# Attention and mixture-of-experts block: an earlier store of the normed rows, a later wait for the stacks, and another order at both ends of the expert tiles

**Profiler page.** How to read it: one execution, slowest core, us unless ns; L and a number is a source line. 1 busy time by engine, 2 the same in 40 slices (tenths; PEclk the granted TensorE clock), 3 DMA queues, 4 the chain that set the end, 5 groups by cost and what they waited for, 6 DMA issues and landing times.

```text
span 647.9 us, 17503 instructions
## 1 busy us (share of the span) xinstructions
PE 598.1 (92%) x5565; PEld 430.7 (66%) x5566; DVE 388.4 (60%) x618; ACT 347.8 (54%) x890; POOL 323.4 (50%) x478
## 2 busy tenths in 40 slices
PE   5998869999999999999788999999999999999991
PEld 4753324444444444444367999999999999999980
DVE  4847759999999999998854333333333444333320
ACT  1653558888888888888523334434333334434330
POOL 5213546676677766777542253344344443334321
PEclk9998879999999999999899999999999999999996
DMA  6557863423243323334476122111211222122214
GB/s 206 196 157 256 282 183 100 115 66 115 80 131 86 105 82 108 97 98 124 147 250 224 23 43 40 32 32 32 40 32 33 40 40 40 32 32 32 31 18 146
DMA packets 56901, 63.72 MB, mean 98 GB/s; under 512 B 8376, under 2 KB 49032, under 8 KB 56720
## 3 DMA queue, kind: packets, MB, share of 16 engines
q1 hardware_dynamic: 44832, 50.53, 24.8%
q0 software_dynamic: 8704, 10.39, 9.7%
q10 hardware_dynamic: 3344, 2.54, 1.2%
HBM read 40.87 MB, written 24.32 MB: 101 GB/s over the span
## 4 chain that ended last, share of the span: by engine, by line
PE 71%; DVE 12%; DMA 5%; issue 4%; ACT 2%; POOL 2%; SPq 1%; DVEq 1%; POOLq 0%; ACTq 0%
PE pair L1510 31%; PE bank L1532 10%; DVE mx L1004 9%; PE bank L1378 7%; PE bank L1366 4%; PE bank L1325 4%; PE pair L1300 4%; PE pair L1306 2%; ACT shared L875 2%; PE bank L1387 2%; PE bank L1503 1%; DMA slot_rows<-pair_now,at_now 1%; DMA sums<-d_all,token_i 1%; DMA big<-mT 1%; PE bank L1337 1%
## 5 line engine op out<-in xcount | busy, mean ns | idle before, releaser
L1004 DVE TENSOR_REDUCE mx<-pair 128x4 f32<-128x512 f32 (+2 forms) x192 | 192.2, 1041 | 17.8 <-PE pair L1306 15.5
L875 ACT ACTIVATE shared<-bank 128x512 f32<-128x512 f32 (+2 forms) x384 | 180.6, 522 | 37.3 <-PE bank L1366 32.3
L934 ACT ACTIVATE d_all<-pair,b12T 128x128 f32<-128x128 f32 x312 | 89.3, 368 | 158.8 <-PE pair L1510 158.8
L756 POOL DMA_INDIRECT sums<-d_all,token_i x39 | 62.8, 1609 | 156.1 <-DVE d_all L1234 99.0
L711 POOL TENSOR_SCALAR_AFFINE_SELECT shared<-shared 128x512 f32<-128x512 f32 x128 | 82.0, 641 | 62.2 <-ACT shared L875 54.6
L1234 DVE SCALAR_TENSOR_TENSOR d_all<-vbuf,slot_sb,d_all 128x256 f32<-128x256 f32 x39 | 18.9, 485 | 120.0 <-ACT d_all L941 120.0
L1378 PE MATMUL bank<-shared,vbuf 128*32 128x512 f32 (+3 forms) x1024 | 90.3, 447 | 0.4 <-POOL shared L711 0.2
L1366 PE MATMUL bank<-big 50*128 50x256 bf16 (+3 forms) x512 | 68.1, 304 | 10.3 <-DMA big<-mT 5.5
L1532 PE MATMUL bank<-shared,d_all 128*128 x312 | 73.7, 380 | 1.4 <-ACT d_all L934 1.4
L1510 PE MATMUL pair<-d_all,x_all 128*128 128x128 f32 x640 | 74.7, 275 | 0.0
L1510 PEld LDWEIGHTS pair<-d_all,x_all 128*128 128x128 f32 x640 | 73.1, 192 | 0.1
(11 more groups left out here) (183 smaller groups left out, 747.6 us busy)
## 6 DMA issues: line engine op xcount, KB each, us to landing
big<-in_L_ffn_W SPq DMA_DIRECT2D x20, 512.0 KB, 3.7
big<-q_stack SPq DMA_DIRECT2D x64, 96.0 KB, 2.4
big<-k_stack SPq DMA_DIRECT2D x64, 96.0 KB, 2.4
shared<-in_L_ffn_W SPq DMA_DIRECT2D x8, 512.0 KB, 6.2
q_stack<-big SPq DMA_DIRECT2D x8, 384.0 KB, 3.3
k_stack<-big SPq DMA_DIRECT2D x8, 384.0 KB, 3.2
x_all<-in_L_attn_x SPq DMA_DIRECT2D x4, 512.0 KB, 9.1
q_stack<-big SPq DMA_DIRECT2D x8, 256.0 KB, 3.1
```

The costliest lines, as they stand in the source:

```text
L756: pool.indirect_dma_start(out=sums, out_offset=bass.IndirectOffsetOnAxis(ap=token_i[:, j:j + 1], axis=0), in_=ybuf[:, j % 2, :], in_offset ...
L875: act.activation(pt[kb][:, 2 * h + c0:2 * h + c0 + heads, :], src, ACT.Exp, scale=SCALE).then_inc(exp_done, 1)
L934: ins = act.activation(hT[layer][:, q, c, :], bank[2 * layer + q][:, c * P:(c + 1) * P], ACT.Gelu, bias=b12T[:, bass.ds((layer * NE + e) * ...
L1004: dve.tensor_reduce(top[:, :, c0:c0 + heads, t], src, X, ALU.max).then_inc(s_read, 1)
```

**Timings so far.**

| | us |
|---|---|
| three runs, median (lowest, highest) | 648.62 (647.71, 652.42) |
| the profiled execution: its time, its span | 649.88, 647.9 |
| TensorE busy | 598.1 (92%) |
| VectorE busy | 388.4 (60%) |
| ScalarE busy | 347.8 (54%) |
| GpSimd busy | 323.4 (50%) |
| store of xn_rows, 2048 KB: issue to landing | 9.5 |
| stack stores of 384 KB, issue to landing | 3.2 to 3.3 |

**Computes.**

```python
xn = layernorm(x)                                   # 2048 rows of 256
q1, k1, q2, k2, v = split(xn @ Wqkv)                # 16 heads, width 8, 8, 8, 8, 16
A1 = softmax(causal(q1 @ k1.T / sqrt(8))) @ v
A2 = softmax(causal(q2 @ k2.T / sqrt(8))) @ v
diff = A1 - lam * A2                                # lam from the four lambda vectors
diff = (1 - LAMBDA_INIT) * diff / sqrt(mean(diff**2) + EPS)
attn = diff @ Wproj
top2 = top_k(softmax(xn @ Wg + bg), 2)
for each expert e:                                  # H = 512
    h = gelu(xn @ W1[e] + b1[e]); h = gelu(h @ W2[e] + b2[e])
    ffn += weight(e, row) * (h @ W3[e] + b3[e])     # only where e is in the row's top two
out = x + attn + ffn
```

**Modification.** SyncE stores the normed rows in front of the fifth stack instead of after the last, and awaits all stacks only behind the maxima of the third unit (the second pass of its step), so the second unit's maxima and the fourth unit's load go ahead of that wait. At the loop's end the slot list is read before the last experts' W1 is loaded, and GpSimd does not await its last scatter. The projections use three PSUM banks in turn for the first nine tiles; the first two tiles' rows are turned and their first layer runs before the last four projections, and VectorE's copies are put into that order. At the end the third last tile's third layer comes before the last tile's first layer, and the last tile's second layer, gelu and third layer are interleaved by chunks of 128.

```diff
...
         w_ready = [sem("w1_ready"), sem("w2_ready")]
         b12T_ps = sem("b12T_ps")
         b12T_ready = sem("b12T_ready")
+        last_l_ps = sem("last_l_ps")
+        last_h_ready = sem("last_h_ready")
         y_ps = sem("y_ps")
         y_ready = sem("y_ready")
         y_biased = sem("y_biased")
...
                 return eng.tensor_tensor(d, d, r, ALU.mult)
             return eng.scalar_tensor_tensor(out=d, in0=d, scalar=c, in1=r, op0=ALU.mult, op1=ALU.mult)
 
+
+        PROJECT_BANK = 3 * (6, 5, 4) + (7, 6, 7, 6, 7, 6, 7)
+
         def project_bank(tt):
-            return bank[(6, 5 if tt < 8 else 7)[tt % 2]]
+            return bank[PROJECT_BANK[tt]]
 
         def row(v, j):
 
...
             sp.wait_ge(minus_in, 16 * 2)
             for u in range(3):
                 load(0, u)
+            sp.wait_ge(xn_ready, TT)
+            sp.dma_start(xn_rows[N:], xn_all[:, 0, :]).then_inc(xn_saved, 16)
+            sp.dma_start(xn_rows[0:N].rearrange("(t p) d -> p t d", p=P), xn_all).then_inc(xn_saved, 16)
             for n in range(FIRST, 11):
                 store(n)
             put_max(0, 0)
             for n in range(11, 4 * B):
                 store(n)
 
-            sp.wait_ge(xn_ready, TT)
-            sp.dma_start(xn_rows[N:], xn_all[:, 0, :]).then_inc(xn_saved, 16)
-            sp.dma_start(xn_rows[0:N].rearrange("(t p) d -> p t d", p=P), xn_all).then_inc(xn_saved, 16)
-            for k in range(4):
-                sp.wait_ge(stacked[k], 16 * 3 * B)
 
             def step(i, r, tail):
                 if not (tail and r == 3):
                     put_max(i + (r + 1) // 4, (r + 1) % 4)
+
+                if r == 1:
+                    for k in range(4):
+                        sp.wait_ge(stacked[k], 16 * 3 * B)
                 if not (tail and r > 0):
                     load(i + (r + 3) // 4, (r + 3) % 4)
                 load_weights(i, r)
...
 
 
 
+            for k in range(4):
+                sp.wait_ge(scattered[k], 16 * (UNITS // 4))
+            sp.dma_start(slot_sb[:, :, :], slot_rows.rearrange("(p j) c -> p j c", p=P)).then_inc(slots_in, 16)
             sp.wait_ge(exp_done, 2 * NG * UNITS + 3)
             sp.wait_ge(pv_done, KB * UNITS + KB)
             for e in range(NE - late_experts, NE):
                 sp.dma_start(w1v[:, e], W1[e].rearrange("(k p) n -> p k n", p=P)).then_inc(w1_late, 16)
-            for k in range(4):
-                sp.wait_ge(scattered[k], 16 * (UNITS // 4))
-            sp.dma_start(slot_sb[:, :, :], slot_rows.rearrange("(p j) c -> p j c", p=P)).then_inc(slots_in, 16)
 
             sp.wait_ge(gathered[1], 16)
             for e in range(FREE_EXPERT):
...
                                          ).then_inc(v_ready, 1)
                 if not (tail and r == 3):
                     next_slots(i + (r + 1) // 4, (r + 1) % 4)
-                pool.wait_ge(scattered[r], 16 * (i + 1))
+                    pool.wait_ge(scattered[r], 16 * (i + 1))
                 assert r < 3 or pr.n == STEPS_OF_4 - 2 * tail
 
             next_slots(0, 0)
...
             save_sums(0, sums_lo)
             act.dma_start(sums[N:], x_all[:, 0, :]).then_inc(sums_lo, 16)
             save_sums(1, sums_lo)
+            save_sums(2, sums_hi)
+
+            act.activation(table[:, :], ident[:, 0:1], ACT.Gelu)
             copy_dT(3, 2)
-            save_sums(2, sums_hi)
-
-            act.activation(table[:, :], ident[:, 0:1], ACT.Gelu)
-            save_sums(3, sums_hi)
 
             act.wait_ge(slots_in, 16)
             act.sem_inc(rows_free, 2)
...
             act.wait_ge(texp_ready, 1)
             gelu(0, 0, 0)
             gelu(0, 0, 1)
+            save_sums(3, sums_hi)
 
             def experts(i, pair, ahead):
+                if not ahead:
+                    e = expert_of(act, i, 0)
+                    for c in range(HC):
+                        act.wait_ge(last_l_ps, 2 * c // HC + 1)
+                        act.activation(hT[1][:, 0, c, :], bank[2 + 2 * c // HC][:, c * P:(c + 1) * P], ACT.Gelu,
+                                       bias=b12T[:, bass.ds((NE + e) * HC + c, 1)]).then_inc(last_h_ready, 1)
+                    rows_out(i, 0)
+                    return
                 for q in pair:
                     gelu(1, i, q)
                 for q in pair:
+                    if ahead == (0,) and q == 0:
+                        rows_out(i, q)
+                        gelu(0, i + 1, q)
+                        continue
                     if q in ahead:
                         gelu(0, i + 1, q)
                     rows_out(i, q)
...
             dve.tensor_tensor(rinv[:, last, :], rinv[:, last, :], rms[:, last, :], ALU.mult).then_inc(norms_ready, 1)
             dve.wait_ge(norms_ready, 1)
             scale_pair(dve, last, 0, 1.0).then_inc(scaled_last[0], 1)
-            for tt in range(6, 12):
-                add_projected(tt)
-
 
             def copy_xT(i, q):
                 dve.wait_ge(xT_ps, 2 * i + q + 1 + 2)
...
                 for q in pair:
                     add_bias(i, q, own[q])
 
+            add_projected(6)
             dve.wait_ge(w12_in, 16 * 3 * (UNITS // 4))
             dve.wait_ge(w1_late, 16 * late_experts)
             dve.wait_ge(texp_ready, 1)
             e = [expert_of(dve, 0, q) for q in range(2)]
+            copy_w(0, 0, e[0])
+            add_projected(7)
+            add_projected(8)
+            copy_w(0, 1, e[1])
+            for tt in range(9, 12):
+                add_projected(tt)
             for q in range(2):
-                copy_w(0, q, e[q])
+                copy_xT(0, q)
             dve.wait_ge(sums_lo, 16 * 3)
             copy_w(1, 0, e[0])
             add_projected(12)
...
             copy_w(1, 1, e[1])
             add_projected(14)
             add_projected(15)
-            for q in range(2):
-                copy_xT(0, q)
             dve.wait_ge(b3_in, 16)
             tile_loop(dve, experts)
 
...
                     pe.wait_ge(dT_early, KC * (b + 1))
                 else:
                     pe.wait_ge(dT_late, KC * (b - 1))
-                if tt >= 2:
-                    pe.wait_ge(proj_read, tt - 1)
-                if tt == 9:
+
+                if tt == 2:
+                    pe.wait_ge(b12T_ready, 1)
+                elif tt == 9:
                     pe.wait_ge(normed, UNITS + 1)
+                elif tt >= 3:
+                    pe.wait_ge(proj_read, max(m for m in range(tt) if PROJECT_BANK[m] == PROJECT_BANK[tt]) + 1)
                 for k in range(KC):
                     mm = pe.matmul(project_bank(tt)[:, 0:D], dT[b][:, k, t * P:(t + 1) * P],
                                    wproj_sb[:, k, :], start=(k == 0), stop=(k == KC - 1))
...
                 ahead = not (tail and r >= 2)
                 a, b, v = iter(range(NG)), iter(range(B_AHEAD, NG + B_AHEAD)), iter(range(KB))
 
-                turns = iter((None, 0, None, 1, None, None))
+                turns = iter((None, None, None, None, 0, 1))
                 for what in ORDER:
                     if what == "A" and tail and r == 3:
                         batch = next(turns)
...
                 e = expert_of(pe, i, q)
                 pe.wait_ge(h_ready[1], 2 * i + q + 1)
                 pe.wait_ge(y_ready, 2 * i + q + 1)
+                pe.wait_ge(w3_in, 16 * NE)
                 y = bank[6 + q][:, 0:D]
                 for k in range(HC):
                     mm = pe.matmul(y, hT[1][:, q, k, :], w3_sb[:, bass.ds((e * HC + k) * D, D)],
                                    start=(k == 0), stop=(k == HC - 1))
                 mm.then_inc(y_ps, 1)
 
+            pe.wait_ge(proj_read, 9)
+            turn_x(0, 0)
+            turn_x(0, 1)
             turn_differences(3)
+            layer1(0, 0)
+            layer1(0, 1)
             for tt in range(12, TT):
                 project(tt)
-            pe.wait_ge(b12T_ready, 1)
-            pe.wait_ge(proj_read, 8)
-            turn_x(0, 0)
-            turn_x(0, 1)
-            layer1(0, 0)
-            layer1(0, 1)
             pe.wait_ge(proj_read, TT)
-            pe.wait_ge(w3_in, 16 * NE)
             pe.wait_ge(texp_ready, 1)
 
+            def last_tile(i):
+
+
+                e = expert_of(pe, i, 0)
+                pe.wait_ge(h_ready[0], 2 * i + 1)
+                pe.wait_ge(w_ready[1], 2 * i + 1)
+                for c in range(HC):
+                    for k in range(HC):
+                        mm = pe.matmul(bank[2 + 2 * c // HC][:, c * P:(c + 1) * P], w2_now[0][:, k * H + c * P:k * H + (c + 1) * P],
+                                       hT[0][:, 0, k, :], start=(k == 0), stop=(k == HC - 1))
+                    if c % (HC // 2) == HC // 2 - 1:
+                        mm.then_inc(last_l_ps, 1)
+                pe.wait_ge(y_ready, 2 * i + 1)
+                pe.wait_ge(w3_in, 16 * NE)
+                for k in range(HC):
+                    pe.wait_ge(last_h_ready, k + 1)
```

(15 more changed lines are left out.)

**After the run.** Faster: a run takes 1.5% less time than it did.

The changed kernel took 639.70 us (median of 4 runs, 638.70 to 641.11) against 649.04 us of the kernel before beside it: a ratio of 0.9854, 95% interval 0.9832 to 0.9877, so 9.5 us less. The profiled execution took 640.52 us with a span of 638.6 us.

A forecast was written before the change was run, and what follows sets the result against it. The prediction took VectorE's row maxima to set the pace between 60 and 150 us, with about 13 us of stall there. It summed 648.6 - 9 - 2 - 1.8 = 635.8, shaded for new waits to 637 us, range 631 to 644.

The forecast's parts named there:

- largest term: Between 60 and 150 us: 9 us gained, out of about 13 us of VectorE stall, by moving the store and wait.
- the fourth unit's keys: Load issued behind the 2 MB store and the second unit's maxima, landing at 98.4 us; to land some 10 us earlier.
- The stacks behind the store: Stores of the fifth and later stacks slip by up to 3 us, mostly within the slack of four part buffers.
- its slower rival: The 2 MB store delays the stacks by 9.5 us, projections wait, only the maxima's 5 us return: 653 us; slower 0.04.
- The passage to the experts: Between the units and the expert tiles: slot list, skipped GpSimd wait and early first layers, net gain 2 us.
- one cost: In the passage, W1's last experts are issued about 4 us later, so VectorE may stand before them with projections behind.
- The end: Last tiles: the third last tile's third layer precedes the last tile's first layer, so scattered adds start earlier: 1.8 us.
- the other two: The terms besides the first: 2 us net in the passage to the experts and 1.8 us at the end.

**Why the forecast of about 637 us came near, with its largest term too large.**

The span of four profiled executions, cut at four instructions: the first shift of the norms on VectorE, ScalarE's copy of the last unit's values (the last copy of outT), the first expert tile's second layer, and the 37th tile's second layer (each row is a difference of starts read from the timelines, in us).

| stretch | before | only the early store and the later wait | all but these two | whole change |
|---|---|---|---|---|
| start to the norms | 308.67 | 301.99 | 305.94 | 300.80 |
| norms to the first second layer (the passage) | 42.64 | 42.94 | 39.74 | 42.92 |
| of it, up to the last copy of outT | 15.12 | 15.28 | 16.71 | 18.33 |
| of it, behind that copy | 27.52 | 27.66 | 23.03 | 24.59 |
| 36 expert tiles | 263.03 | 263.02 | 263.03 | 263.05 |
| 37th tile to the end | 33.56 | 33.65 | 31.79 | 31.83 |

**The main cause.** The gain of 9.5 us (ratio 0.9854) has two parts of about the same size. The early store of the normed rows and the later wait for the stacks ended TensorE's wait of 5.13 us for the second unit's maxima and, with nothing else changed, gave 5.5 us (0.9916, 0.9893 to 0.9940); the rest of the change without them gave 5.0 us (0.9923, 0.9896 to 0.9950), in its profiled execution 2.9 us in the passage to the experts and 1.8 us at the end of the tiles. Together the two parts make 10.5, which is within the interval of the whole.

**Where the stall was: right for the maxima, misread for the keys.** The prediction said that the second unit's maxima were held up by the 2 MB store of the normed rows, and the fourth unit's keys behind them, until 98.4 us. The maxima, forecast to land near 80 us, were there by 79.01 us, when TensorE used them. With the store alone moved, TensorE's idle time before the maxima fell from 5.13 to 2.22 us. With the wait alone moved it stayed at 5.14 and the time did not change (ratio 1.0, 0.9986 to 1.0014), because the maxima, issued 1.39 us earlier, still landed behind the 2 MB. With both, the step from the first unit's values to the second's shrank from 14.19 to 8.42 us and the kernel took 5.5 us less, against 11.02 us and 3.1 us less for the store alone. So the wait is worth something only once the store is out of the way. The keys that landed at 98.4 us, though, were the fifth unit's, issued at 95.14 us behind the third unit's maxima. The last of the fourth unit's was issued at 85.58 us, and TensorE began that unit at 90.50 us with no idle time ahead. After the change the fourth unit's keys landed at 82.41 us, and TensorE waited 1.19 us for them.

**How much of it: wrong by 3.5 us.** The prediction took 9 us here, out of 13 us by which VectorE was less busy between 60 and 150 us than in the steady part. That term measured 5.5 us. Busy time lost against the steady part isn't all stall of these two transfers: VectorE is short of work there also while the last query groups are still projected and split, and that remains (from 60 to 75 us it is busy 10.70 of 15 us after the change). Nor was VectorE the fullest engine of the steady part, as was said ahead of the prediction: from 200 to 300 us TensorE was busy 97.44 us and VectorE 94.22. The sum should have been taken from the distance of two units' values. Before, that was 14.19 us for the first pair and 8.12 for the second; the third pair was at 7.37 (101.80 to 109.17), so at most 6.82 + 0.75 = 7.6 us could be had. The second pair did not come down (8.48 us after), since each of these steps still waits for its keys, about 1 us. Not all that was had is idle time, either: the first step without its wait was 14.19 - 5.13 = 9.06 us before and 8.58 - 1.19 = 7.39 after, because TensorE's granted clock was 0.63 from 86.7 to 91.5 us, behind the long wait (eight matmuls with 384 columns took 1.51 us, and 0.85 after the change, at a granted clock of 1.00).

**The stacks behind the store: no slip.** The prediction allowed them up to 3 us, and its slower rival 9.5. The 13th query group was projected at 59.41 us with the store moved, 59.61 before. Between 40 and 60 us the DMA engines moved 333 GB/s instead of 246, so the store did fill gaps.

**The passage to the experts: about 2 us forecast; 2.9 us in one execution and nothing in another.** The prediction named three gains (the slot list read ahead of the W1 loads, one wait that GpSimd skips, first layers that run while the last projections wait) and one cost (W1's last experts issued 4 us later). The gains are there behind the last copy of outT, where the passage shrank from 27.52 to 23.03 us without the early store and to 24.59 in the whole change; GpSimd, for one, took up the last difference 2.63 us behind that copy in both, instead of 4.12. How much each of them gave was not tried one by one. Two steps of the argument failed.

First, W1's last experts were said to be issued 4 us later, because they now wait for the slots' scatter. They were not: W1 went out at 319.18 us, 0.05 us after the last copy of outT began, as before (323.84, 323.79), and VectorE stood 0.78 us for it, before 1.33. But the change also moves two batches' transposes (3.63 us of TensorE) in front of the last 24 of the last unit's matmuls with values, which the prediction overlooked, and the copy itself comes later after the norms: by 3.2 us here, by 1.6 and 1.0 us in the two other executions with this order. Part of the 3.2 goes by the execution: TensorE stood 4.09 us for GpSimd's masks ahead of the last unit's values, against 2.91 and 2.92 us of idle time there in the other two. With those transposes put back, the copy came 2.80 us earlier than in the whole change and the first second layer no earlier (43.27 us after the norms), because W1's issue then did wait for the scatter, and TensorE ran at half clock (0.50 from 334 to 339 us) behind the wait of VectorE for it. That kernel took 643.92 us, a ratio of 0.9888 against the changed kernel's 0.9854, so the overlooked delay was not seen to cost anything.

Second, a new wait was missed: VectorE stood 5.17 us for the first sums to be stored. In the changed order VectorE adds the eighth projected tile only behind its copy of W1 (329.87 us, behind 329.26), and ScalarE's store of the sums, which awaits this, went out at 330.32 us, behind five W3 loads issued at 329.73 us by SyncE. Before, the sums had a lead of 2.17 us over W3 (334.93, 337.10), and VectorE did not wait for them. Beside the W3 loads the sums took some 8.7, 7.4 and 6.1 us in three executions; with W3 held back until the sums were stored, they took at most 3.03 us. The Trainium skill, page "DMA: Bandwidth & Descriptors", section "Issuing engines are not separate DMA queues", says that DMAs of different issuing engines run on the same 16 DMA engines and interleave; this trace agrees, with 8.7 against 3.03 us. The wait cost less than its length: where it was 2.58 us (without the early store) the passage behind the copy of outT took 23.03 us, and with W3 held back, where it was gone, 23.09, since VectorE then stood for TensorE's projections. At 5.17 us it was 24.59, so it cost 1.5 us. The other 1.6 us by which the whole change's passage is longer than 39.74 lie ahead of that copy.

**The end: right.** Forecast 1.8 us; the last stretch went from 33.56 to 31.83 us, 1.73 us less (31.79 to 32.1 us in all four profiled executions with that part), and the third last tile's rows are added 1.77 us earlier, so the end came forward with them. What interleaving the last tile's layers gave by itself was not tried.

So the sum came near because the first term was 3.5 us too large and the sum was shaded by 1.2 us, while the other two, 3.8 us forecast, measured 5.0 us. That the errors nearly cancel is luck.

**What stays open.** The table's first row cannot be read as the gain of the early store: without it, the execution with the rest of the change reached the norms 2.73 us earlier than before too. 1.64 us of this is one projection, which took 3.60 us before and 1.96 there, as the last section shows, and 0.65 us the step from the second unit's values to the third's (8.12 and 7.47 us), which before had 0.60 us of waiting for keys. Why the wait for the sums was 2.6 us in one execution and 5.2 in another isn't settled by single profiles; the timed ratios stand above them. Nor is it settled what each edit in the passage gave.

**What to carry to other kernels.**

Where two waits in a row hold the same transfer, taking away the outer one alone can measure zero; look for what the transfer then stands behind, and move both. Price such a stall by the distance between two repeats of the same instruction against their steady distance, not by an engine's missing busy time. When a store or a load changes its place, look which transfers of another queue start at the same moment: here a store took 8.7 us beside five loads and at most 3.03 us without them. And price a new wait by what stands behind it: one of 2.58 us cost nothing here, one of 5.17 us cost 1.5.

**What the runs showed of the hardware.**

The same four matmuls of one query projection took 3.60 us in the execution before and 1.96 us in that of the changed kernel, after the same idle time of TensorE (1.96 and 1.95 us). Five us of both, the kernel before first (busy us of the engines, then the granted clock):

```profile
59.00:64.00 5.00, 4.09 (x12) 1.48 (x12) 2.25 (x7) 0.76 (x2) 0.49 (x1) 0.66 0.56 187
```

```profile
59.00:64.00 5.00, 3.64 (x15) 1.66 (x16) 3.75 (x8) 1.26 (x3) 1.45 (x2) 1.00 0.52 174
```

The granted clock fell to its lower level (1.2 GHz) for most of the first and stayed at 2.4 GHz in the second. Of the eight profiled executions it fell so in three (3.58 to 3.65 us for these matmuls), in part in one (3.15) and not in four (1.96), each time after 1.95 or 1.96 us of idle time. One of the three has the last unit's transposes put back and is the changed kernel's code up to this point, so it goes by the execution and not by the code. A profile of one execution carries such a 1.6 us as if it were the change's.
